# Causal mask of 31 query columns by constant stack rows 97 to 127, mask products of 192 columns

### What does this kernel compute?

```python
scores = jnp.einsum('bhse,bhte->bhst', Q, K) * scale
causal = jnp.tril(jnp.ones((S, S), bool))
scores = jnp.where(causal[None, None], scores, jnp.asarray(-1000000000.0, scores.dtype))
attn = jax.nn.softmax(scores, axis=-1)
ctx = jnp.einsum('bhst,bhtd->bhsd', attn, V)
```

### Which lines change?

The mask of queries 96 to 126 (of the first 128 of each half) goes into partitions 97 to 127 of the stacks. There the query stack holds a one in the column of "its" query, and the key stack -1e30 at every key later than that query. The score product becomes 128 rows deep, and the mask product of the eight wide units covers 2 x 96 columns. GpSimd writes the constant rows once, before it starts storing the input: two memsets of 32 x 2048, two selects over 32 x 4096 elements and two over 32 x 1024.

```diff
@@ first_stacks (sync) @@
-                    sp.wait_ge(cleared, 1)
-                    sp.wait_ge(other_cleared, 1)
+                    sp.wait_ge(cleared, 2)
+                    sp.wait_ge(other_cleared, 2)
@@ gpsimd, after the constants @@
+                pool.wait_ge(first_ready, N_FIRST)
+                pool.wait_ge(const_ready, 5)
+                pool.wait_ge(v_cleared, 6)
+                pool.wait_ge(rows_ready, 1)
+                for b in range(2):
+                    pool.memset(k_stack[b][ROWS:P].bitcast(F32), 0.0).then_inc(k_rows_ready, 1)
+                pool.wait_ge(cleared, 1)
+                pool.wait_ge(other_cleared, 1)
+                for b in range(2):
+                    by_block = q_stack[b][ROWS:P].rearrange("p g i (q s) -> p (g i) q s", s=SEQ)[:, :, :, 0:P]
+                    pool.affine_select(out=by_block, in_=by_block, compare_op=ALU.not_equal, fill=1.0, base=ROWS - 1,
+                                       pattern=[[0, GROUPS * LANES], [0, 2], [-1, P]], channel_multiplier=1).then_inc((cleared, other_cleared)[b], 1)
+                pool.wait_ge(k_rows_ready, 2)
+                for b in range(2):
+                    by_block = k_stack[b][ROWS:P].rearrange("p g (q s) -> p g q s", s=SEQ)[:, :, :, 0:P]
+                    pool.affine_select(out=by_block, in_=by_block, compare_op=ALU.is_ge, fill=MASKED, base=ROWS - 1,
+                                       pattern=[[0, GROUPS], [0, 2], [-1, P]], channel_multiplier=1).then_inc(k_rows_ready, 1)
+                pool.wait_ge(k_rows_ready, 4)
+                pool.wait_ge(cleared, 2)
+                pool.wait_ge(other_cleared, 2)
                 for b in range(2):
                     pool.dma_start(k_stack[b][ROWS:ROWS + 1].bitcast(F32), ones[0:GROUPS * CHUNK // P, :]).then_inc(ones_ready, 16)
@@ score_unit (tensor) @@
-                    rows = slice(0, ROWS + 1)
+                    rows = slice(0, P)
...
-                        last = pe.matmul(by_lane[:, :, 0:P], ident_b[:], mask_ts[:, lanes, :], start=False, stop=True, skip_group_check=True)
+                        masked = slice(0, P if u >= 2 * GROUPS else ROWS)
+                        last = pe.matmul(by_lane[:, :, masked], ident_b[:], mask_ts[:, lanes, masked], start=False, stop=True, skip_group_check=True)
```

More of the change, by code:

```diff
@@ L333, in first_and_attention @@
         const_ready, cleared, ones_ready = s.sem("const_ready"), s.sem("cleared"), s.sem("ones_ready")
+        k_rows_ready = s.sem("k_rows_ready")
         v_cleared, other_cleared = s.sem("v_cleared"), s.sem("other_cleared")
```

### What does the profiler show before the change?

One profiled execution on the slowest core, in us unless ns is written; L12 is line 12 of the kernel. 1 busy time (PEld: TensorE's weight loads), 2 busy tenths in 40 slices (PEclk: granted clock), 3 DMA queues, 4 the chain that ended last, 5 costly groups with the idle time before them and its releaser, 6 DMA issues. The chain is left out here.

```text
span 973.8 us, 25188 instructions
## 1 busy us (share of the span) xinstructions
PE 931.2 (96%) x7602; PEld 733.4 (75%) x7602; DVE 696.0 (71%) x3195; ACT 532.0 (55%) x1248; POOL 507.0 (52%) x677
## 2 busy tenths in 40 slices
PE   5689999999999999999999999999999999999997
PEld 5356665666666666666666589999999998989896
DVE  5868989878878778877878645555555554568887
ACT  2673555556655556655565645555555554554442
POOL 9342443577777777667777425544545444431010
PEclk8799999999999999999999999999999999999999
DMA  9486463554465554544442042222212222258874
GB/s 249 123 258 213 170 213 117 142 149 138 137 177 143 144 154 135 143 125 134 120 141 72 23 127 65 66 67 65 62 57 67 66 67 58 67 168 217 244 208 130
DMA packets 139765, 127.12 MB, mean 131 GB/s; under 512 B 17338, under 2 KB 121908, under 8 KB 139636
## 3 DMA queue, kind: packets, MB, share of 16 engines
q1 hardware_dynamic: 116336, 68.94, 26.4%
q0 software_dynamic: 20592, 56.43, 18.5%
q10 hardware_dynamic: 2708, 0.15, 0.2%
HBM read 57.15 MB, written 42.60 MB: 102 GB/s over the span
## 5 line engine op out<-in xcount | busy, mean ns | idle before, releaser
L1468 DVE CUSTOM_DVE_ANT_0 att_masked_st<-att_m_ps,att_mask_st 128x128 bf16<-128x128 f32 (+1 forms) x1024 | 308.6, 353 | 77.7 <-PE att_m_ps L1053 35.7
L862 ACT ACTIVATE att_probs<-att_t_ps 128x512 f32<-128x512 f32 x384 | 229.6, 599 | 182.6 <-PE att_t_ps L1075 146.4
L1710 POOL DMA_INDIRECT y_scratch<-moe_y,moe_row_now x136 | 131.6, 968 | 156.3 <-DVE moe_y L1964 114.8
L670 POOL DMA_INDIRECT slot_x<-xs,att_slot_now x128 | 128.1, 1001 | 66.2 <-PE att_t_ps L1075 32.0
L1958 DVE TENSOR_TENSOR moe_hidden<-moe_gate,moe_up_ps 128x352 f32<-128x352 f32 x136 | 70.9, 521 | 111.5 <-ACT moe_gate L1885 111.1
L1787 PE MATMUL moe_y_ps<-w_down,moe_hidden_t 128*128 (+1 forms) x816 | 114.5, 276 | 2.7 <-DVE moe_y L1964 2.2
L1885 ACT ACTIVATE moe_gate<-moe_gate_ps 128x352 f32<-128x352 f32 x136 | 63.1, 464 | 97.7 <-PE moe_up_ps L1770 97.7
L1787 PEld LDWEIGHTS moe_y_ps<-w_down,moe_hidden_t 128*128 128x128 f32 (+1 forms) x816 | 102.2, 192 | 4.4 <-issue 4.1
L677 POOL TENSOR_SCALAR_AFFINE_SELECT att_probs<-att_probs 128x512 f32<-128x512 f32 x120 | 77.6, 655 | 38.5 <-PE att_t_ps L1073 22.8
L1468 DVE DVE_READ_ACCUMULATOR2_ANT att_row_max<- 128x1 f32 x1024 | 84.4, 82 | 0.1
L1096 PE MATMUL att_pv_ps<-att_probs,att_v_ones 128*32 128x256 f32 x1024 | 81.8, 391 | 0.0
(11 more groups left out here) (269 smaller groups left out, 2105.8 us busy)
## 6 DMA issues: line engine op xcount, KB each, us to landing
att_k_stack<-att_qk_parts POOLq DMA_DIRECT2D x96, 128.0 KB
slot_x<-xs POOLq DMA_DIRECT2D x17, 516.0 KB, 3.6
xs<-slot_x SPq DMA_DIRECT2D x34, 258.0 KB, 2.9
xs<-xn_scratch SPq DMA_DIRECT2D x32, 256.0 KB
mlp_rows<-y_scratch POOLq DMA_DIRECT2D x16, 512.0 KB, 5.5
even_stack<-att_qk_parts SPq DMA_DIRECT2D x192, 32.0 KB
att_odd_stack<-att_qk_parts SPq DMA_DIRECT2D x192, 32.0 KB
first_words<-in_L_attn_hidden_states SPq DMA_DIRECT2D x8, 512.0 KB, 8.0
```

The costliest lines, as they stand in the source:

```text
L670: pool.indirect_dma_start(env["slot_x"][:], bass.IndirectOffsetOnAxis(ap=slot_now[c.parity][:, col:col + 1], axis=0), xs[c.parity][:, t, k ...
L862: act.activation(probs[:, m % PT, :], t_ps[m % 2][:], ACT.Exp).then_inc(exp_done, 1)
L1468: last = dve.tensor_tensor_reduce(out=masked_st[m % 2][:, part], in0=m_ps[m % 2][:, part], in1=mask_st[:, SEQ - width:], scale=1.0, scalar ...
L1710: pool.indirect_dma_start(env["y_dram"][:], bass.IndirectOffsetOnAxis(ap=row_now[q.parity][:, t:t + 1], axis=0), y[c.parity][:], None).the ...
```

### What were the times without the change?

| | |
|---|---|
| median of 3 runs | 983.79 us |
| profiled execution | 975.54 us, span 973.8 us |
| TensorE busy, whole span | 931.2 us (96%) |
| VectorE, ScalarE, GpSimd busy | 696.0, 532.0, 507.0 us |
| TensorE busy from 200 to 300 us | 99.83 us, granted clock 1.00 |
| VectorE, ScalarE, GpSimd busy from 200 to 300 us | 81.92, 59.88, 73.45 us |
| TensorE busy from 20 to 30 us | 5.47 us, granted clock 0.50 |
| VectorE busy from 20 to 30 us | 9.18 us |

### Faster or slower?

New time over old: 1.0106, so slower.

The kernel after took 990.77 us (median of 4 runs, 988.05 to 993.58), the kernel before beside it 982.35 us (977.68 to 986.04): a ratio of 1.0106, 95% interval 1.0070 to 1.0142. The kernel is slower by 1.1%, and above the forecast range.

The account below looks back on a forecast made before the run. The prediction took TensorE to set the attention's pace, with GpSimd's new work at the start mostly absorbed by slack. It summed 983.8 - 4 + 0.5 = 980.3 us, range 975.5 to 985.5.

Parts of the forecast that it names:

- What sets the pace in the attention, and the columns as work on its path: Attention, 200 to 300 us: TensorE busy 99.83 us at granted clock 1.00, so a column removed there can shorten the span.
- A mask product loses 20 to 27 ns: Attention: 64 of 256 columns off each of 256 mask products saves 20 to 27 ns each, 5 to 6.8 us in all.
- The deeper product costs nothing: Attention: the score product keeps 512 columns, and its depth of 128 instead of 97 rows was expected to cost nothing.
- Half of the units gain in full; the others, in front of weight loads of 128 columns, gain little, since a load ends last: Attention: units followed by 32-column loads gain 128 x 27 ns = 3.4 us; those before 128-column f32 loads gain little.
- 4 us of gain: Attention: 3.4 us from the half gaining in full, with part of the rest, makes 4 us off the kernel.
- 13 us of work for GpSimd, which its idle time and the gaps between stores take up: Start: GpSimd's memsets and selects take 13 us; 6.25 us idle before its first store and later gaps absorb the remaining 7.
- I charge 0.5 us: Start: 0.5 us added to the kernel's time for GpSimd's new memsets and selects.
- GpSimd's selects slow VectorE's normalisation: Start, rival: this or late stores delaying key stacks costs 7 us against 4 gained, 987 us; slower by over 0.5%: 0.09.

### Why was the prediction wrong?

The kernel became 8.4 us slower (990.77 against 982.35 us) because the memsets and selects with which GpSimd writes the constant rows run just while VectorE computes the layer norm's mean and inverse root. Each tensor-scalar instruction of VectorE that meets one of them, and each with two SBUF inputs that meets a select, stands until it is over, and the whole start waits for this chain. With the same memsets and selects issued from 73 us instead of 26 us, the kernel with the whole change took 979.86 us against 979.13 before, ratio 1.0007 (0.9979 to 1.0035). With the rows written at the start and the products left as they were, the ratio was 1.0170 (1.0131 to 1.0210).

The chain by numbers: from the end of the input statistics to the first normalised tile VectorE took 7.28 us before, 17.50 us after, and 6.14 us in a kernel in which GpSimd was idle from 25.98 us, before the chain's first tensor-scalar instruction. The waits of the kernel after add up to 11.4 us: 1.3 and 1.2 us at two pairs beside the memsets of 1.8 us, 3.7 and 3.6 us at two instructions beside the selects of 3.88 us, and 0.8 us at each of two beside the small selects. The kernel before paid 1.1 us of the same kind, for its own last memsets. Nothing else can go on, as the profile's window from 30 to 40 us shows (TensorE, ScalarE and DMA at zero). In the profiled pair the first tile was 11.9 us late, 43.01 against 31.12 us. The input's statistics ended 1.7 us later there, at 25.51 instead of 23.84 us, before any added instruction, but that alone costs little: in two kernels without the rows the statistics ended at 25.41 and 25.48 us and the first tile came at 31.57 and 31.62 us, since the chain then met no memset. So 11.4 of the 11.9 us are the added instructions. Less the 2 us that the attention gains (below), this leaves 9.4 us, near the 8.4 us of the medians.

Point by point:

- *What sets the pace in the attention, and the columns as work on its path*: right. TensorE stayed 99.68 us busy from 200 to 300 us at granted clock 1.00.
- *A mask product loses 20 to 27 ns*: right, 284 to 257 ns. *The deeper product costs nothing*: right, 412 ns for 512 columns at either depth (412 to 414 in the kernel after), and its weight load 190 ns at either. The Trainium skill, "TensorE: Matmul & The Clock Gate", section "LDWEIGHTS (loading the stationary operand)", has the load's time follow the columns and not the rows; the trace agrees.
- *Half of the units gain in full; the others, in front of weight loads of 128 columns, gain little, since a load ends last*: right for the first half, and for most of the second. Two kinds follow each other in TensorE's timeline. Before:

```profile
87.27 0.28 PE L1075 MATMUL att_t_ps<-att_mask_ts,att_ident_b 128*128 128x256 bf16 x1
87.48 0.64 PE L1096 MATMUL att_pv_ps<-att_probs,att_v_ones 128*32 128x256 f32 x8
...
88.84 0.28 PE L1075 MATMUL att_t_ps<-att_mask_ts,att_ident_b 128*128 128x256 bf16 x1
88.88 0.64 PE L1053 MATMUL att_m_ps<-att_k_stack,even_stack 96*128 96x128 f32 x4
89.36 0.44 PE L1073 MATMUL att_t_ps<-even_stack,att_k_stack 97*128 97x512 f32 x1
```

  and after:

```profile
100.70 0.26 PE L1097 MATMUL att_t_ps<-att_mask_ts,att_ident_b 128*128 128x192 bf16 x1
100.89 0.64 PE L1118 MATMUL att_pv_ps<-att_probs,att_v_ones 128*32 128x256 f32 x8
...
102.25 0.26 PE L1097 MATMUL att_t_ps<-att_mask_ts,att_ident_b 128*128 128x192 bf16 x1
102.29 0.64 PE L1074 MATMUL att_m_ps<-att_k_stack,even_stack 96*128 96x128 f32 x4
102.77 0.45 PE L1094 MATMUL att_t_ps<-even_stack,att_k_stack 128*128 128x512 f32 x1
```

  From the mask product to the product with V it is 0.21 us before and 0.19 after (214 and 186 ns, medians of 67 and 68 from 150 to 400 us); where the row-maximum products with loads of 128 columns follow directly, it is 0.52 us to the next score product both times. Of the 134 units of that stretch before, 67 are of the first kind, and 50, followed by row-maximum products or by the projections, gain at most 3 ns up to the next score product. The other 17, followed by the transposes of the attention's result, gain about 30 ns although their loads have 128 columns, too.
- *4 us of gain*: twice what came. The time from one chunk to the next fell by 0.12 us (29.55 to 29.42 us), 2 us over 16 chunks. No time confirms even that: with the shorter products alone the ratio was 1.0007 (0.9978 to 1.0036), and a gain above 0.22% is excluded. The forecast was right about the steps between TensorE's products: 84 of 134 units with 27 ns each are, over 256 units, an estimate of 4.3 us. It does not all arrive, since TensorE, ahead by these, then waits elsewhere. Twice a chunk a row-maximum product follows a transpose of the result. From the fourth chunk to the twelfth it began 25 to 27 ns after it in all 16 cases before; in the kernel after it was 26 to 28 ns in 11 cases and 50 to 342 ns in five, the longest of them waits for VectorE's row maxima. That is 0.1 us a chunk. It is read from single traces, and not shown to be the reason: one kernel with the old products had three such waits, too.
- *13 us of work for GpSimd, which its idle time and the gaps between stores take up*: the size was right (3.63 + 3.88 + 3.87 + 2.20 = 13.6 us), and so was the slack: with GpSimd held idle until 38.92 us the kernel took 982.53 us against 980.77, ratio 1.0021 (0.9993 to 1.0048).
- *"I charge 0.5 us" for the start*: this is the step that failed. It counted GpSimd's time against GpSimd's slack and charged nothing to VectorE, on which the start waits; the waits there measured 11.4 us. The prediction named this very way ("GpSimd's selects slow VectorE's normalisation") with 7 us, but left it out of the sum and gave a slower kernel a chance of 0.09. The trace of before had the evidence: two tensor-scalar instructions of 64 columns of the same chain took 1.38 and 1.32 us beside GpSimd's memsets (from 24.67 us), where two of the same size, once those memsets were over, took 0.20 and 0.19 us (from 26.38 us).

Why some of VectorE's instructions wait and others do not: beside memsets, which only write, the tensor-scalar instructions wait and those with two inputs keep their 0.23 or 0.29 us; beside selects, which also read, those with two inputs wait as well (1.08 us). With the selects replaced by memsets of the same elements, the two-input instructions were back at 0.29 us and the tensor-scalar ones still took up to 3.50 us. The Trainium skill states this rule, in "SBUF — State Buffer", section "Who interferes with whom": VectorE and GpSimd share one pair of ports under an exclusive lock, held for a whole instruction; VectorE needs it for copies and tensor-scalar instructions in their two-port modes, and, against a GpSimd instruction that reads, also for one with two SBUF inputs. The traces here agree on which instructions wait. In one place the wait was longer than that of one instruction: in the kernel before, GpSimd's last memsets began 0.28 us apart, and a tensor-scalar instruction that began at 24.67 us ended at 26.05 us, just after the last of them, though three of them had begun after it.

Open: with the rows alone the kernel was 1.7% slower, with the whole change 1.1%. The products' 2 us are 0.2% of that. The remaining 0.4% lies between two separate groups of runs whose intervals overlap (1.0131 to 1.0210, 1.0070 to 1.0142), so that it is neither established nor explained; in the profiled pair it arises after the first exponent of the attention, which came at 97.83 and 97.93 us. From the thirteenth chunk on, the chunks of the attention took 30.2 to 30.5 us in the kernel after, against 28.8 to 29.7 us in the profiled execution of before; three kernels with the products of before had 30.0 to 31.2 us there, too, so this is not put down to the change.

### What carries over to other kernels?

Slack of the engine that gets new work is half of the question; the other half is which engine runs beside it and whether that one is on the critical path. Before adding GpSimd memsets or selects over long rows, look at what VectorE does in that stretch: a chain of short dependent instructions can wait out a long GpSimd instruction at each meeting, and the profile shows it as busy time of VectorE, not as a wait. Look for instructions there that last many times their usual time, and place such work where VectorE reads PSUM (the row maxima here kept their 0.42 us beside a select), or where nothing waits for it.

### What did the runs show of the hardware?

- A tensor-scalar instruction of VectorE of 0.23 us took 3.91 us beside a GpSimd select of 3.88 us over 32 partitions only. That GpSimd worked on another tensor and on a quarter of the partitions only gave no relief: the instruction ended 0.08 us after the select.
- VectorE's statistics instructions, with one SBUF input, took their 0.22 us apiece (40 in 8.68 us) beside GpSimd's memsets, and the row maxima, with one input in PSUM, their 0.42 us beside a select.
- A series of short GpSimd memsets, begun 0.28 us apart, held a tensor-scalar instruction of VectorE for 1.38 us, until after the last of them, where 0.20 us is usual.
- Six copies with 31 partitions as their outer dimension, 1.5 MB together, kept a queue from 23 to 100 us, at 21 to 22 GB/s where nothing else ran.
